# Four layer-norm row pairs by ScalarE, a residual written into PSUM ahead of its products, and a new order of calls

### What is the reference?

```python
x = _layernorm(x + _L0_gnn_ref(x, adj, ...))   # relu(sum_k (T^k x) Wk + bk), T: row-normalised adj * exp(leaky_relu(.))
x = _layernorm(x + _L1_gnn_ref(x, adj, ...))   # 8 heads: relu(tanh(adj * (Xc Xp^T)) Xp)
x = _layernorm(x + _L2_gnn_ref(x, adj, ...))   # w = softmax over nodes of sum_m(q k^T * adj); w * v
x = _layernorm(x + _L3_gnn_ref(x, adj, ...))   # adj (relu(adj (relu(adj x W1 + b1)) W2 + b2) W3) + b3
```

### What was edited?

1. `norm_rows(1, l2)` and `norm_rows(1, l3)`, two instructions each, go from VectorE to ScalarE, as `Identity(y * rs + shift)`. VectorE makes `shift = -mean * rs` in a new small call, `norm_shift`. Who reads the rows of the second norm waits for the engine that wrote them.
2. For lane 3, VectorE writes residual plus bias (`c_x3b`) straight into the PSUM area in which `c_out` then adds its product, for both graphs. The identity product `c_x3` and the addition `c_sum(l3, 0)` are gone. The areas lie in other banks than before: the third support of lane 3 goes to halves of the banks of l1 and l0, the output sums to l3's and l0's first banks.
3. The sequences of calls of TensorE, ScalarE and VectorE are reordered in many places (the opening, the splits of the weights, the third and fourth layers, the end); the one early call of `exp` of ScalarE moves to the start, and GpSimd's `eps_parts` goes first.

The diff, with most of the pure reorderings cut:

```diff
--- before.py
+++ after.py
@@ -150,6 +150,7 @@
         self.st = st[:, n]
         self.mv = [sb(f"mv{i}_{n}", [P, G, 2]) for i in range(4)]
         self.rs = [sb(f"rs{i}_{n}", [P, G]) for i in range(4)]
+        self.shift = [sb(f"shift{i}_{n}", [P, G]) for i in range(4)]
...
@@ -162,10 +163,6 @@
     def masked(self, turn):
 
         return 4 * (self.n // 2) + 2 * turn + self.n % 2 + 1
-
-    def by_bank(self, b):
-
-        return self.n == LANES - 1 and b >= 1
 
     def bank(self, n):
         return self.ps[:, n, :]
...
@@ -304,6 +301,8 @@
         eps_ready = sem("eps_ready")
         rs_ready = [sem(f"ln{n}_rs_ready") for n in range(4)]
         x_ready = [sem(f"ln{n}_out_ready") for n in range(4)]
+        shift_ready = [sem(f"ln{n}_shift_ready") for n in range(4)]
+        x_act_ready = [sem(f"ln{n}_out_by_act_ready") for n in range(4)]
 
...
@@ -323,6 +322,28 @@
             blocks[name] = pack[at:at + rows * width].rearrange("(p w) -> p w", p=rows)
             at += rows * width
         out_dram = out.rearrange("(i b) n d -> i n b d", b=G)
+
+        def s3_at(t, b):
+
+            return (l0.half(1, 1), l1.half(0, 1))[b] if t is l3 else t.half(b, 1)
+
+        def out_at(t, b):
+
+            return (l3, l0)[b].half(0, 0) if t is l3 else t.half(b, 0)
+
+        ACT_ROWS = {1: (2, 3)}
+
+        def rows_by_act(n, t):
+
+            return t.n in ACT_ROWS.get(n, ())
+
+        def wait_x(engine, n, t):
+
+            act_lanes = ACT_ROWS.get(n, ())
+            if rows_by_act(n, t):
+                engine.wait_ge(x_act_ready[n], act_lanes.index(t.n) + 1)
+            else:
+                engine.wait_ge(x_ready[n], t.n + 1 - sum(1 for m in act_lanes if m < t.n))
 
...
@@ -440,7 +461,7 @@
 
             def turn_rows(t, src, n, bank, done):
 
-                pe.wait_ge(x_ready[n], t.at(1))
+                wait_x(pe, n, t)
                 for c in range(C):
                     for b in range(G):
...
@@ -675,7 +696,7 @@
 
             def c_ax(t):
 
-                pe.wait_ge(x_ready[2], t.at(1))
+                wait_x(pe, 2, t)
                 through_adj(t, t.x3, 0, ax_mm)
 
...
@@ -704,31 +725,32 @@
             def c_s3(t, b):
 
                 pe.wait_ge(h_hi_ready[2], t.at(1))
-                if b == 1:
+                if t is l3:
+
+                    pe.wait_ge(y_ready[3], (l0, l1)[b].at(G, 2 - b))
+                elif b == 1:
 
                     pe.wait_ge(h_ready[2], t.at(1))
 
-                high_rows(t.half(b, 1), t.h2_hi, b, W_S3, D, True)
+                high_rows(s3_at(t, b), t.h2_hi, b, W_S3, D, True)
 
             def c_s3_lo(t, b):
 
                 pe.wait_ge(h_lo_ready[2], t.at(1))
-                low_rows(t.half(b, 1), t.h2_lo, b, W_S3, D).then_inc(s_mm[3], 1)
+                low_rows(s3_at(t, b), t.h2_lo, b, W_S3, D).then_inc(s_mm[3], 1)
 
             def c_h2(t):
 
                 pe.wait_ge(s_ready[2], t.at(1))
                 through_adj(t, t.s, 1, h_pre_mm[2])
 
-            def c_x3(t, b):
-
-                pe.wait_ge(x3b_ready, t.at(1))
-                pe.matmul(t.half(b, 0), ident[:], t.yb[:, b, :], start=False, stop=False, skip_group_check=True)
-
             def c_out(t, b):
 
                 pe.wait_ge(s_ready[3], t.at(G, b + 1))
-                pe.matmul(t.half(b, 0), t.adj[:, b, :], t.s[:, b, :], start=not t.by_bank(b), stop=True,
+                if t is l3:
+
+                    pe.wait_ge(x3b_ready, t.at(1))
+                pe.matmul(out_at(t, b), t.adj[:, b, :], t.s[:, b, :], start=t is not l3, stop=True,
                           skip_group_check=True).then_inc(o_mm, 1)
 
...
@@ -782,53 +804,53 @@
             a_y2_main(l0, 0, 1)
             a_y2_main(l0, 1, 1)
             start()
-            start_bias()
             has_weights(1, 0)
             a_y2_main(l0, 0, 0)
             a_y2_main(l0, 1, 0)
             a_y2_s(l0, 0)
             a_y2_s(l0, 1)
+            start_bias()
             has_weights(1)
             a_y2(l1, 0)
+            has_consts()
+            a_si(l0)
             a_y2(l1, 1)
             a_xw1(l1, 0)
-            has_consts()
...
             c_h1_lo(l3)
+            c_out(l0, 1)
             c_h2(l2)
-            c_s3(l1, 1)
-            c_out(l0, 1)
             c_s3_lo(l1, 0)
-            c_s3_lo(l1, 1)
             c_s2(l3)
             c_s2_lo(l3)
             c_out(l1, 0)
-            c_s3(l2, 0)
-            c_s3_lo(l2, 0)
+            c_s3(l1, 1)
+            c_s3_lo(l1, 1)
             c_h2(l3)
             c_out(l1, 1)
+            c_s3(l2, 0)
             c_s3(l2, 1)
+            c_s3_lo(l2, 0)
             c_s3_lo(l2, 1)
+            c_s3(l3, 0)
             c_out(l2, 0)
-            c_s3(l3, 0)
+            c_s3_lo(l3, 0)
             c_out(l2, 1)
-            c_s3_lo(l3, 0)
             c_s3(l3, 1)
-            c_x3(l3, 1)
+            c_s3_lo(l3, 1)
             c_out(l3, 0)
-            c_s3_lo(l3, 1)
             c_out(l3, 1)
 
...
@@ -1044,6 +1065,15 @@
 
                 act.wait_ge(score_ready, t.masked(turn))
                 act.activation(t.attn[:, q], t.attn[:, q], ACT.Tanh).then_inc(attn_ready, 1)
+
+            def norm_rows(n, t):
+                y, dst = ((t.ya, t.x1), (t.ya, t.x2), (t.yb, t.x3))[n]
+
+                act.wait_ge(rs_ready[n], t.at(1))
+                act.wait_ge(shift_ready[n], ACT_ROWS[n].index(t.n) + 1)
+                for b in range(G):
+                    op = act.activation(dst[:, b], y[:, b], ident_f, bias=t.shift[n][:, b:b + 1], scale=t.rs[n][:, b:b + 1])
+                op.then_inc(x_act_ready[n], 1)
 
             def b_x2_hi(t):
                 evacuate(t.x2_hi, 1, x2t_mm, x2_hi_ready, t)
@@ -1086,46 +1116,47 @@
             def c_s3(t, b):
 
                 act.wait_ge(s_mm[3], t.at(G, b + 1))
-                act.activation(t.s[:, b], t.half(b, 1), copy).then_inc(s_ready[3], 1)
+                act.activation(t.s[:, b], s3_at(t, b), copy).then_inc(s_ready[3], 1)
...
             load_first()
             xa_hi(l0, [0])
+            start()
             split_weights(0, 0)
             xa_hi(l0, [1])
...
             a_exp(l2)
             a_xw1(l2)
-            split_weights(7)
-            a_x1_hi(l0)
             a_x1_hi(l1)
...
             a_xct(l1)
             a_tanh(l0, 0)
+            split_weights(6)
             a_tanh(l1, 0)
...
             c_exp(l1)
+            norm_rows(1, l3)
+            c_h_hi(l0, 1)
             b_qk(l2)
             b_x2_hi(l3)
+            split_weights(7)
             c_h(l0, 1)
-            c_h_hi(l0, 1)
             c_exp(l2)
+            b_qk(l3)
             c_s2(l0)
-            b_qk(l3)
             c_ax_hi(l1)
+            c_h_hi(l0, 2)
             c_h(l0, 2)
-            c_h_hi(l0, 2)
...
@@ -1226,15 +1258,14 @@
 
             def norm_stats(n, t, graphs=range(G)):
                 for b in graphs:
-                    y = (t.ya, t.ya, t.yb, t.yo)[n]
-                    if n == 3 and t.by_bank(b):
-
-                        y = t.ps
+                    if n == 3 and t is l3:
 
                         dve.wait_ge(o_mm, t.at(G, b + 1))
+                        y = out_at(t, b)
                     else:
                         dve.wait_ge(y_ready[n], norm_step(n, t, graphs))
-                    op = dve.bn_stats(t.st[:, n, b, 0:6], y[:, b, 0:D])
+                        y = (t.ya, t.ya, t.yb, t.yo)[n][:, b, 0:D]
+                    op = dve.bn_stats(t.st[:, n, b, 0:6], y)
                 op.then_inc(st_ready[n], 1)
 
             def norm_aggr(n, t, graphs=range(G)):
@@ -1248,14 +1279,19 @@
 
             def norm_rows(n, t, graphs=range(G)):
                 y, dst = ((t.ya, t.x1), (t.ya, t.x2), (t.yb, t.x3), (t.yo, t.x4))[n]
-                if n == 3 and t.by_bank(graphs[-1]):
-                    y = t.ps
 
                 dve.wait_ge(rs_ready[n], norm_step(n, t, graphs))
                 for b in graphs:
-                    op = dve.tensor_scalar(dst[:, b, :], y[:, b, 0:D], t.mv[n][:, b, 0:1],
+                    y_b = out_at(t, b) if n == 3 and t is l3 else y[:, b, 0:D]
+                    op = dve.tensor_scalar(dst[:, b, :], y_b, t.mv[n][:, b, 0:1],
                                            t.rs[n][:, b:b + 1], ALU.subtract, ALU.mult)
                 op.then_inc(x_ready[n], 1)
+
+            def norm_shift(n, t):
+
+                dve.wait_ge(rs_ready[n], t.at(1))
+                dve.scalar_tensor_tensor(t.shift[n][:], t.mv[n][:, :, 0], -1.0, t.rs[n][:], ALU.mult, ALU.mult)\
+                   .then_inc(shift_ready[n], 1)
 
             def a_sum(n, t):
 
@@ -1394,9 +1430,17 @@
 
                 dve.wait_ge(b3_loaded, 16)
 
-                dve.wait_ge(x_ready[2], t.at(1))
-                dve.tensor_tensor(t.yb, t.x3, b3_rows[:].unsqueeze(1).broadcast_to([P, G, D]), ALU.add)\
-                   .then_inc(x3b_ready, 1)
+                wait_x(dve, 2, t)
+                if t is l3:
+
+                    dve.wait_ge(s_ready[2], t.at(1))
+
```

(226 more changed lines are left out.)

### What does the profiler show before the change?

One profiled execution on the slowest core, in us unless ns is written; L12 is line 12 of the kernel. 1 busy time (PEld: TensorE's weight loads), 2 busy tenths in 40 slices (PEclk: granted clock), 3 DMA queues, 4 the chain that ended last, 5 costly groups with the idle time before them and its releaser, 6 DMA issues.

```text
span 111.5 us, 2451 instructions; the slowest of 8 cores (109.5 to 111.5 us)
## 1 busy us (share of the span) xinstructions
PE 101.9 (91%) x922; PEld 93.6 (84%) x922; DVE 85.7 (77%) x232; ACT 63.1 (57%) x143; POOL 16.2 (15%) x38
## 2 busy tenths in 40 slices
PE   7988499999999999999999799999999999999930
PEld 7878499999999887879977668899999999999810
DVE  0233367698796788989899599998999865789991
ACT  2531475512556907478774794467578686887210
POOL 7000000002200000050330002220220020033460
PEclk9999999999999999999999999999999999999999
DMA  2989999910000000000000000000000000002124
GB/s 56 215 218 279 292 266 199 320 59 0 3 6 0 0 0 6 0 3 0 6 0 0 0 6 0 0 3 6 0 0 0 0 0 6 0 0 77 64 94 141
DMA packets 5094, 6.48 MB, mean 58 GB/s; under 512 B 854, under 2 KB 3292, under 8 KB 5084
## 3 DMA queue, kind: packets, MB, share of 16 engines
q1 hardware_dynamic: 4652, 5.95, 19.0%
q10 hardware_dynamic: 432, 0.39, 1.5%
HBM read 5.29 MB, written 1.05 MB: 57 GB/s over the span
## 4 chain that ended last, share of the span: by engine, by line
PE 56%; DVE 20%; DMA 9%; issue 5%; POOL 3%; ACT 2%; SPq 1%; POOLq 1%; DVEq 0%; ACTq 0%
DMA space<-in_pack 9%; PE ps L453 6%; DVE space L1347 5%; PE ps L432 4%; PE ps L411 4%; PE ps L433 4%; PE ps L412 4%; PE ps L413 4%; POOL rs L1578 3%; DVE stats L1237 3%; PE ps L437 3%; PE ps L534 3%; PE ps L462 3%; PE ps L464 3%; PE ps L470 3%
## 5 line engine op out<-in xcount | busy, mean ns | idle before, releaser
L1578 POOL TENSOR_TENSOR rs<-mv,neg_half 128x2 f32<-128x2 f32 (+1 forms) x20 | 14.2, 716 | 91.9 <-DVE mv L1246 91.9
L411 PE MATMUL ps<-w_hi,split 128*128 128x256 f32 (+1 forms) x48 | 14.8, 308 | 2.5 <-DVE split L1288 1.4
L432 PE MATMUL ps<-w_lo,split 128*128 128x256 f32 (+1 forms) x48 | 14.7, 326 | 0.0
L412 PE MATMUL ps<-w_lo,split 128*128 128x256 f32 (+1 forms) x48 | 13.5, 281 | 0.0
L413 PE MATMUL ps<-w_hi,split 128*128 128x256 f32 (+1 forms) x48 | 13.5, 281 | 0.0
L433 PE MATMUL ps<-w_hi,split 128*128 128x256 f32 (+1 forms) x48 | 13.4, 299 | 0.0
L1256 DVE TENSOR_SCALAR space<-space,mv,rs 128x256 f32<-128x256 f32 x31 | 11.3, 403 | 1.7 <-POOL rs L1578 1.5
L1046 ACT ACTIVATE space<-space 128x1024 f32<-128x1024 f32 x8 | 8.5, 1057 | 7.2 <-DVE space L1347 6.9
L1237 DVE BATCH_NORM_STATS2 stats<-space 128x6 f32<-128x256 f32 x31 | 11.8, 417 | 0.4
L411 PEld LDWEIGHTS ps<-w_hi,split 128*128 128x128 f32 x48 | 9.0, 188 | 3.2 <-ACT w_hi L981 2.9
L991 ACT ACTIVATE space<-ps 128x512 f32<-128x512 f32 x16 | 9.1, 600 | 3.7 <-PE ps L437 2.0
(11 more groups left out here) (101 smaller groups left out, 230.5 us busy)
## 6 DMA issues: line engine op xcount, KB each, us to landing
space<-in_pack SPq DMA_DIRECT2D x7, 256.0 KB, 8.4
w_raw<-in_pack SPq DMA_DIRECT2D x5, 256.0 KB, 7.6
out<-space SPq DMA_DIRECT2D x8, 128.0 KB, 1.8
space<-in_pack SPq DMA_DIRECT2D x6, 128.0 KB, 8.0
w_raw<-in_pack ACTq DMA_DIRECT2D x3, 128.0 KB, 4.3
w_raw<-in_pack SPq DMA_DIRECT2D x1, 384.0 KB, 6.8
wv_cols<-in_pack SPq DMA_DIRECT2D x1, 262.5 KB, 7.2
w_raw<-in_pack SPq DMA_DIRECT2D x1, 128.0 KB, 6.1
```

What stands on the lines that cost most here:

```text
L411: pe.matmul(dst, left[1], right[0], start=start, stop=False, skip_group_check=True)
L412: pe.matmul(dst, left[0], right[1], start=False, stop=False, skip_group_check=True)
L432: pe.matmul(dst, hi[:, c, b, :], w_low, start=start and c == 0, stop=False, skip_group_check=True)
L1578: pool.tensor_tensor(t.rs[n][:, part], t.mv[n][:, part, 1], neg_half[:, part], ALU.pow)\
```

### How fast was the old version?

| what | us |
|---|---|
| time, median of 2 runs (112.14 to 112.41) | 112.28 |
| the profiled execution, its own time | 113.3 |
| the profiled execution, span of the slowest core (core 2) | 111.5 |
| spans of the other seven cores | 109.5 to 110.3 |
| TensorE busy with products | 101.9 (91%) |
| VectorE busy | 85.7 (77%) |
| ScalarE busy | 63.1 (57%) |
| GpSimd busy | 16.2 (15%) |
| chain that ended last: TensorE / VectorE / DMA / GpSimd / ScalarE | 56% / 20% / 9% / 3% / 2% |

### What did the forecast say?

TensorE was taken to bound the kernel through its body, with VectorE busy near the end. Gains in body, end (0.3 and 0.2 us) and opening summed to about 1.1 us, giving 111.2 us, range 109.7 to 112.7 us.

### Did it help?

New time over old: 1.0056, so slower.

The changed kernel is slower: 113.06 us median of 43 executions (111.83 to 123.98) against 112.25 us of the kernel before (42 executions). The ratio is 1.0056, 95% interval 1.004 to 1.0072.

What follows compares the result with a forecast made beforehand.

Steps and rivals of the forecast that it cites:

- The opening: In the opening, bias products put into TensorE's 1.44 us wait for lane 1's low part return about 0.2 us.
- The body: In the body, row instructions handed to ScalarE take about 1.2 us off VectorE, returning 0.3 to 0.5 us at most.
- The end: Near the end, dropped addition and identity products, less PSUM costs, gain 0.3 us; the last calls' order 0.2 us more.
- The strongest way to the other side: ScalarE runs second norm's rows late, third-layer weight split adds 0.7 us to VectorE; TensorE waits, kernel about 113.2 us.

### Why was the prediction wrong?

I predicted 111.2 us (109.7 to 112.7), a gain of 1.1 us; the kernel took 113.06 us against 112.25 (ratio 1.0056, so it is slower by 0.56%). The main cause is one call in VectorE's opening. The change makes the low part of the second chunk of lane 0's x ahead of the low part of the first weight chunk, so TensorE's first real product waits for a transfer that it does not need. It started at 5.45 to 6.94 us where it had started at 4.75 to 5.69 us, and in three of eight cores TensorE then ran its first twelve products every 0.21 us instead of every 0.12 us. Those cores ended at 111.2 to 111.3 us; of the other five, four ended at 109.3 to 109.5 us and one, whose next weight chunk landed late, at 110.9 us. The slowest core is the time. With only that call put back the kernel took 111.77 us beside 111.84 us of the kernel before (ratio 0.9992, 0.9964 to 1.002), and core spans of 110.6 us or more fell from 33% to 4%. In the changed kernel 39 of 44 executions had at least one such core, with the call put back 3 of 10. With four more warm-up products instead it took 112.03 us (ratio 1.0024), so about half of the loss, or more, is the low clock behind the idle time. The same call moved alone in the kernel before changed nothing that could be measured (112.19 us beside 111.84, ratio 0.9999, 0.9957 to 1.0041): the call is shown to be what the changed kernel loses by, and why the kernel before bears it stays open.

Step by step:

- **The opening, a gain of 0.2 us from putting the bias products into a wait.** This is the step that failed. I took the wait from the slowest core alone, read it as the cost of a late transfer, and looked only at where the calls of TensorE went. The call of VectorE that moved in the same opening was in the diff, and I gave it no term. The gain was not there either. The wait that I meant to fill (1.44 us ahead of lane 1's products) stood in one core of eight; in the other seven these products started at 11.64 to 12.26 us before the change, and in the four quickest cores of the changed kernel they start at 11.66 to 12.02 us. In its three late-clock cores they start at 13.88 to 14.03 us.
- **The body, 0.3 to 0.5 us from taking rows off VectorE.** Right in kind, and right in size for that part: with the opening mended, the stretch from the third layer's first product with the adjacency to the last output product takes 43.26 us, and 43.58 us with the rows put back on VectorE. In the time of the kernel this 0.3 us does not stand out (ratio 0.9992 against 1.0005, intervals overlapping). With the rest of the change the stretch shrank by 0.8 us (44.06 to 43.26).
- **The end, 0.3 us from calls dropped and 0.2 us from the order.** Wrong, if less costly. From the start of the last product pass to the start of the last norm's statistics 0.42 us became 1.00 us, so 0.6 of the 0.8 us was given back there, and 0.2 us is left of body and end together, where I had added up 0.8 to 1.0 us. Both graphs of the last lane arrive together and VectorE has a queue in front of them. That the queue is the reason was read from the timeline and not shown. With the opening mended, moving one call of that queue (the rows of lane 1's first output graph) behind the next sum and statistics gave nothing (111.97 us, ratio 1.0006), since a wait of 0.51 us for TensorE took the place of one of 0.43 us for GpSimd.
- **The strongest way to the other side, ScalarE late and VectorE full with the last weights' split, 113.2 us.** The time (113.06 us) was near by luck, since it came by another road: TensorE was busy 18.67 us of 60 to 80 us, against 18.75 before, and with the opening mended and all of that left in place nothing was lost (ratio 0.9992).

So even without the miss the forecast gain of 1.1 us was not there: 0.9992, interval 0.9964 to 1.002, is a gain of at most some 0.4 us.

### What carries over to other kernels?

In a diff that only reorders calls, look first at each engine's first few: ask of every call that moved ahead of another which transfer it waits for, and what stands behind it. Where a kernel's time is that of the slowest of eight cores, read all eight spans and openings; a delay that strikes a third of the cores strikes nearly every execution (39 of 44 here). Before filling a wait, look whether the other cores have it too, and compare at a point behind everything that was moved. If TensorE is warmed up by hand, have its real work there when the warm-up ends, or make the warm-up long enough to bridge the wait on a bad day.

### What did the runs show of the hardware that was not expected?

- An idle time right after the warm-up did not always cost the clock. In the swapped kernel before, core 2 started its first product at 7.00 us and ran at 0.12 us; in the changed kernel core 3 started at 6.94 us and ran at 0.21 us. Of the 24 cores in the three traces with the late low part and ten warm-up products, 7 ran all twelve products slowly; in all 7 the last warm-up pass had started no earlier than 4.95 us, which is the pace of a warm-up that never sped up, and an idle time of 0.55 to 1.55 us followed. That alone does not decide it: core 5 of the changed kernel had the same pace of warm-up and 0.98 us of idle time, and ran at 0.12 us. In the traces with the early low part (32 cores) and with fourteen warm-up products (8 cores) none did.
- The slow level then held until about 10 us: in core 3 of the changed kernel the spacing falls from 0.21 to 0.12 us only behind 10.24 us, although TensorE had worked without a break from 6.94 us on.
- The granted clock's column says 1.00 over 5 to 10 us in that core, with products at the spacing of the low level. Later falls do show in it: 0.50 from 10.5 to 20.5 us, behind 2.02 us of idle time, in the core that ended at 114.9 us. For the first microseconds the spacing of products is the better witness.
